# Third stage of a fused kernel: expert products in four 64x64 tiles, routing shared between two engines

### What does this kernel compute?

```python
def _L1_ffn_ref(x, router_w, router_b, expert_w, expert_b):
    B, N, D, C, E, K = (8, 4096, 64, 64, 8, 2)
    router_probs = jax.nn.softmax(x @ router_w + router_b, axis=-1)
    top_p, top_i = jax.lax.top_k(router_probs, K)
    top_p = top_p / jnp.sum(top_p, axis=-1, keepdims=True)
    expert_out = jnp.einsum('bnd,edc->bnec', x, expert_w) + expert_b
    gathered = jnp.take_along_axis(expert_out, top_i[..., None], axis=2)
    return jnp.einsum('bnk,bnkc->bnc', top_p, gathered)
...
t = t + _L1_ffn_ref(_ln_t(t), L1_ffn_router_w, L1_ffn_router_b, L1_ffn_expert_w, L1_ffn_expert_b)
```

### What was edited?

An expert's weight is now one 64x64 matrix, kept in both halves of the partitions. A step covers both halves of the tokens: four products, one for each pair of row half and column half of the array, the second half of the tokens going to the other image's partitions. The second half of `X` is copied with its images exchanged by DMA beforehand (`x_swap`), and its result is stored from `y_swap`. The gates of both token halves are packed in the two row halves, so that an expert's gates are repeated by two 64x128 products; TensorE repeats the gates of two experts and then takes the products of two. VectorE multiplies 1024 tokens at a time. The mean is taken off by TensorE with a centring matrix, ScalarE keeps the centred tokens, and GpSimd normalises them two pairs ahead. Of the 23 routing operations, which are the same as before, GpSimd does 12 (`first_rank`, `second_rank`, `gate_values`, `gate_split`) and VectorE 11, with a semaphore between any two.

```diff
+    sel = np.zeros((2, C, EXPERTS, 2, C), np.float32)
+    for part in range(3):
+        for img in range(2):
+            for e in range(EXPERTS):
+                sel[:, part * 2 * EXPERTS + img * EXPERTS + e, e, img, :] = 1.0
+    return sel.reshape(P, -1)
...
-MOE_PACK = {"w_expert": EXPERTS * 2 * C, "w_router": 2 * EXPERTS, "b_router": EXPERTS, "b_expert": 2 * C}
+MOE_PACK = {"w_expert": EXPERTS * C, "w_router": 2 * EXPERTS, "b_router": EXPERTS, "b_expert": 2 * C}
...
+    w_expert, w_router = np.tile(w_e.transpose(1, 0, 2).reshape(1, C, -1), (2, 1, 1)), np.zeros((2, C, 2, EXPERTS), np.float32)
...
+GATE_PARTS = 3
+PART_COLS = 2 * EXPERTS
+TOKENS = 3
+RING_E = 3
+RESULT_IN, LOGITS_IN, SECOND_IN, CHOICE_IN = 0, 0, 1, 3
+CENTRE_IN, VAR_IN, GATES_IN = 1, 3, 6
...
+        centre = sb("centre", [P, P])
...
+        tokens = sb("tokens", [P, TOKENS, N])
...
+        gates_t = sb("gates_t", [P, 2, HALF], BF16)
+        gated = sb("gated", [P, RING_E, 2, HALF])
+        x_swap = sb("x_swap", [P, 2, HALF])
+        y_swap = sb("y_swap", [P, 2, HALF])
+        route_ps = tmp.enter_context(nc.psum_tensor("e_route", [P, 2, HALF], F32))
+        rep_ps = [tmp.enter_context(nc.psum_tensor(f"e_rep{b}", [P, 2, HALF], F32)) for b in range(2)]
+        out_ps = tmp.enter_context(nc.psum_tensor("e_out", [P, 2, HALF], F32))
...
+        def first_value(eng, pair):
+            eng.wait_ge(s_logits_in, pair + 1)
+            eng.tensor_reduce(best[:, 0], logits[:, :, :, :], AX_X, ALU.max).then_inc(s_route, 1)
+            after(eng, pair, 1)
...
+        def first_rank(eng, pair):
+            after(eng, pair, 2)
+            eng.tensor_tensor(hit[:, :, :, :], hit[:, :, :, :], rank, ALU.mult).then_inc(s_route, 1)
...
+        def gate_split(eng, pair):
+            after(eng, pair, 18)
+            wait(eng, s_gates_ps, pair)
+            eng.tensor_copy(parts(0), gates[:, :, :, :]).then_inc(s_route, 1)
...
+                def swap_in(p):
+                    for img in range(2):
+                        sp.dma_start(x_swap[rows(1 - img), p % 2, :], k.X[rows(img), p, half_cols(1)]).then_inc(s_swapped[p % 2], 16)
+                sp.dma_start(gate_sel[:, :], dram["gate_sel"]).then_inc(s_sel, 16)
+                for p in range(2):
+                    swap_in(p)
                 y = k.out.rearrange("(p i) c h w -> i c p (h w)", i=2)
+                for p in range(PAIRS):
+                    sp.wait_ge(s_fin, p * 2 + 1)
                     for img in range(2):
+                        sp.dma_start(y[img][:, p, half_cols(0)], k.X[rows(img), p, half_cols(0)]).then_inc(s_out[p % 2], 16)
+                    sp.wait_ge(s_fin, p * 2 + 2)
+                    for img in range(2):
+                        sp.dma_start(y[img][:, p, half_cols(1)], y_swap[rows(1 - img), p % 2, :]).then_inc(s_out[p % 2], 16)
+                    if p + 2 < PAIRS:
+                        swap_in(p + 2)
...
+                def centred(p):
+                    wait(pe, s_logits_in, p)
+                    wait(pe, s_gates_t, p - 1)
                     for h in range(2):
+                        mm = pe.matmul(route_ps[:, h, :], centre[:, :], k.X[:, p, half_cols(h)], start=True, stop=True)
+                    mm.then_inc(s_mean, 1)
+                def variance(p):
+                    pe.wait_ge(s_square, p + 1)
+                    pe.wait_ge(s_kept, p + 1)
                     for h in range(2):
+                        mm = pe.matmul(route_ps[:, h, :], k.const("ln_avg"), ln_buf[:, h, :], start=True, stop=True)
+                    mm.then_inc(s_var, 1)
+                def router(p):
+                    pe.wait_ge(s_tok, p + 1)
+                    for b in range(BLK):
+                        mm = pe.matmul(route_ps[:, 0, b * 2 * EXPERTS:(b + 1) * 2 * EXPERTS], tokens[:, p % TOKENS, b * P:(b + 1) * P],
+                                       w_router[:, :], start=True, stop=True)
+                    mm.then_inc(s_logits, 1)
+                def transpose_gates(p):
+                    pe.wait_ge(s_route, (p + 1) * N_ROUTE)
+                    pe.wait_ge(s_log, min(p + 2, PAIRS))
+                    for b in range(QB_U):
+                        for x in range(2):
+                            mm = pe.matmul(route_ps[rows(x), 1, b * P:(b + 1) * P], gate_parts[:, x * QB_U + b, :], ident16[:, :],
+                                           start=True, stop=True)
+                    mm.then_inc(s_gates_ps, 1)
+                def repeat_gates(p, e):
+                    n = p * EXPERTS + e
+                    if e == 0:
+                        pe.wait_ge(s_gates_t, p + 1)
+                    wait(pe, s_gated, n - 1)
+                    for x in range(2):
+                        mm = pe.matmul(rep_ps[n % 2][:, x, :], selector[rows(x), e * P:(e + 1) * P], gates_t[rows(x), p % 2, :],
+                                       start=True, stop=True)
+                    mm.then_inc(s_rep, 1)
+                def bias(p):
+                    wait(pe, s_fin, p * 2)
+                    for part in range(3):
+                        for x in range(2):
+                            pe.matmul(out_ps[:, x, :], be_parts[rows(x), part, :], gates_t[rows(x), p % 2, :],
+                                      start=(part == 0), stop=False, skip_group_check=True)
+                def experts(p, e):
+                    n = p * EXPERTS + e
+                    pe.wait_ge(s_gated, n + 1)
                     for h in range(2):
+                        for img in range(2):
+                            mm = pe.matmul(out_ps[rows(img if h == 0 else 1 - img), h, :], w_expert[rows(img), e, :],
+                                           gated[rows(img), n % RING_E, h, :], start=False, stop=(e == EXPERTS - 1),
+                                           skip_group_check=True)
+                    mm.then_inc(s_expert, 1)
+                pe.wait_ge(s_centre, 1)
+                centred(0)
+                variance(0)
+                router(0)
+                centred(1)
+                variance(1)
+                router(1)
+                transpose_gates(0)
+                for e in range(2):
+                    repeat_gates(0, e)
+                for p in range(PAIRS):
+                    bias(p)
+                    for e in range(EXPERTS):
+                        for ahead in ((e + 2, e + 3) if e % 2 == 0 else ()):
+                            if ahead < EXPERTS:
+                                repeat_gates(p, ahead)
+                            elif p + 1 < PAIRS:
+                                repeat_gates(p + 1, ahead - EXPERTS)
+                        experts(p, e)
+                        if e == CENTRE_IN and p + 2 < PAIRS:
+                            centred(p + 2)
+                        if e == VAR_IN and p + 2 < PAIRS:
+                            variance(p + 2)
+                        if e == GATES_IN - 1 and p + 1 < PAIRS:
+                            transpose_gates(p + 1)
+                    if p + 2 < PAIRS:
+                        router(p + 2)
...
+                def square(p):
+                    act.wait_ge(s_mean, p + 1)
+                    wait(act, s_tok, p)
+                    act.activation(ln_buf[:, :, :], route_ps[:, :, :], ACT.Square).then_inc(s_square, 1)
+                def keep(p):
+                    act.activation(xc[:, :, :], route_ps[:, :, :], ACT.Copy).then_inc(s_kept, 1)
+                def rstd(p):
+                    act.wait_ge(s_var, p + 1)
+                    act.activation(ln_buf[:, :, :], route_ps[:, :, :], ACT.Ln, bias=eps[:, 0:1]).then_inc(s_log, 1)
+                    act.wait_ge(s_log, p + 1)
+                    act.activation(ln_buf[:, :, :], ln_buf[:, :, :], ACT.Exp, scale=-0.5).then_inc(s_rstd, 1)
+                def gap_exps(p):
+                    after(act, p, 9)
                     act.activation(gap_exp[:, :, :], gap[:, :, :], ACT.Exp).then_inc(s_gapexp, 1)
+                def keep_gates(p):
+                    act.wait_ge(s_gates_ps, p + 1)
+                    act.activation(gates_t[:, p % 2, :], route_ps[:, 1, :], ACT.Copy).then_inc(s_gates_t, 1)
                 act.preload_act_table_set(EXP_LN)
+                act.wait_ge(s_eps, 1)
+                square(0)
+                keep(0)
+                rstd(0)
+                square(1)
+                keep(1)
+                gap_exps(0)
+                rstd(1)
+                keep_gates(0)
+                for p in range(PAIRS - 1):
+                    if p + 2 < PAIRS:
+                        square(p + 2)
+                    gap_exps(p + 1)
+                    if p + 2 < PAIRS:
+                        keep(p + 2)
+                        rstd(p + 2)
+                    keep_gates(p + 1)
...
+                def add_router_bias(p):
+                    dve.wait_ge(s_logits, p + 1)
+                    dve.tensor_tensor(logits[:, :, :, :], route_ps[:, 0, 0:BLK * 2 * EXPERTS].rearrange("p (b i e) -> p i b e", b=BLK, i=2),
```

(266 more changed lines are left out.)

107 lines of the change are left out of this document (8 added, 99 removed).

### What does the profiler show before the change?

One profiled execution on the slowest core, in us unless ns is written; L12 is line 12 of the kernel. 1 busy time (PEld: TensorE's weight loads), 2 busy tenths in 40 slices (PEclk: granted clock), 3 DMA queues, 4 the chain that ended last, 5 costly groups with the idle time before them and its releaser, 6 DMA issues. The chain is left out here.

```text
span 2604.4 us, 50059 instructions
## 1 busy us (share of the span) xinstructions
PE 2443.6 (94%) x20488; PEld 1445.4 (55%) x20488; DVE 1672.1 (64%) x2296; ACT 1298.8 (50%) x2048; POOL 1721.3 (66%) x1003
## 2 busy tenths in 40 slices
PE   6999999999999999999999699999999999977888
PEld 3445445455455454454554377777777777753343
DVE  5766666666766666667665356766676666665666
ACT  3545555555555555554555365656665666541110
POOL 3767777777877777777778377777777777740000
PEclk9999999999999999999999799999999999998999
DMA  4000000000000000000000000000000000000000
GB/s 108 1 9 1 1 9 1 9 1 1 9 1 1 9 1 9 1 1 9 1 1 1 18 2 10 10 2 10 2 10 10 2 10 10 2 3 8 17 17 25
DMA packets 6116, 22.98 MB, mean 9 GB/s; under 512 B 1264, under 2 KB 1264, under 8 KB 5888
## 3 DMA queue, kind: packets, MB, share of 16 engines
q1 hardware_dynamic: 5600, 18.45, 2.9%
q10 hardware_dynamic: 288, 1.32, 0.2%
HBM read 11.37 MB, written 4.19 MB: 6 GB/s over the span
## 5 line engine op out<-in xcount | busy, mean ns | idle before, releaser
L436 POOL TENSOR_TENSOR sums<-sums,prob 128x1024 f32<-128x1024 f32 x384 | 922.0, 2401 | 260.3 <-ACT prob L467 229.6
L570 DVE TENSOR_REDUCE half_max<-rows 128x2 f32<-128x1024 f32 x508 | 621.9, 1224 | 360.7 <-PE rows L781 359.5
L467 ACT ACTIVATE prob<-scores 128x1024 f32<-128x1024 f32 x512 | 497.9, 1024 | 411.9 <-PE scores L805 404.6
L820 PE MATMUL o_acc<-prob,v_keys 128*64 128x512 f32 x2048 | 487.1, 597 | 0.0
L1667 POOL TENSOR_TENSOR da_mask<-consts,da_high 128x512 fp32r<-128x512 f32 x256 | 304.5, 1189 | 228.3 <-DVE da_low L1494 132.0
L1667 POOL TENSOR_TENSOR da_mask<-consts,da_low 128x512 fp32r<-128x512 f32 x256 | 295.4, 1154 | 0.0
L820 PEld LDWEIGHTS o_acc<-prob,v_keys 128*64 128x64 f32 x2048 | 142.3, 137 | 255.6 <-issue 228.5
L781 PE MATMUL rows<-k_hi,q_hi 64*128 64x512 f32 x1016 | 232.6, 454 | 20.9 <-DVE half_max L570 20.5
L781 PEld LDWEIGHTS rows<-k_hi,q_hi 64*128 64x128 f32 x1016 | 95.5, 184 | 211.6 <-issue 149.2
L436 POOL TENSOR_TENSOR sums<-prob 128x1024 f32<-128x1024 f32 x64 | 151.8, 2371 | 85.4 <-ACT prob L467 85.4
L1532 DVE TENSOR_TENSOR weights<-bank,g 128x512 f32<-128x512 f32 x256 | 159.2, 683 | 72.2 <-ACT bank L1406 69.4
(11 more groups left out here) (225 smaller groups left out, 3737.5 us busy)
## 6 DMA issues: line engine op xcount, KB each, us to landing
taps<-taps SPq DMA_DIRECT2D x16, 256.0 KB, 2.9
out_dram<-X SPq DMA_DIRECT2D x16, 256.0 KB, 3.1
X<-in_x_dram SPq DMA_DIRECT2D x6, 512.0 KB, 10.5
h_cond<-in_L_conv_q_cond_dram SPq DMA_DIRECT2D x16, 128.0 KB, 2.7
X<-in_x_dram SPq DMA_DIRECT2D x4, 256.0 KB, 4.5
h_cond<-in_L_conv_k_a_cond_dram SPq DMA_DIRECT2D x8, 128.0 KB, 2.6
h_cond<-in_L_conv_k_b_cond_dram SPq DMA_DIRECT2D x8, 128.0 KB, 2.9
mamba_weights<-in_w_mamba_dram SPq DMA_DIRECT2D x1, 977.0 KB, 16.4
```

The costliest lines, as they stand in the source:

```text
L436: pool.tensor_tensor(sums[:, u % 2, :, :], so_far, prob[:, t % RING, :, :], ALU.add).then_inc(s_sum, 1)
L467: act.activation(prob[:, t % RING, :, :], scores[t % 2][:, :, :], ACT.Exp, scale=float(C) ** -0.5).then_inc(s_exp, 1)
L570: dve.tensor_reduce(half_max[:, u % 2, :, i // 2, i % 2], rows_at(p, r)[:, :, :], AX_X, ALU.max).then_inc(s_rows_free, 1)
L820: mm = pe.matmul(o_acc[head_rows(x), :], v_keys[:, 1 - m, b, h * C:(h + 1) * C], prob[:, t % RING, x, :], start=(b == 0), stop=(b == STEPS ...
```

### What were the times without the change?

| what | value |
|---|---|
| median of three runs | 2601.19 us (2598.02 to 2604.4) |
| profiled execution, its own time | 2606.17 us |
| its span in the trace | 2604.4 us |
| busy share of the span | TensorE 94%, VectorE 64%, ScalarE 50%, GpSimd 66% |
| third stage begins (first mean product, L1816) | 2336.4 us |
| first gate product of its loop (L1847) | 2362.4 us |
| last result (L2024) begins | 2599.57 us |

### What was expected?

The prediction took TensorE to bound the third-stage loop, with VectorE mattering as much after the change; 2601 us less 86 us in the loop plus 8 us ahead of it gave 2523 us, range 2500 to 2565 us.

### Faster or slower?

The edit saved 2.9% of the run time.

The changed kernel takes 2524.32 us (median of four runs, 2523.05 to 2526.58), against 2601.74 us for the kernel before beside it: a ratio of 0.9706, 95% interval 0.9695 to 0.9718. It is 77 us faster.

A forecast was written before the change was run, and what follows sets the result against it.

The forecast's parts named there:

- Four tiles overlap: Third-stage loop: products on all four quadrants overlap, so the expert products fall from 17.4 to about 8.7 us a pair.
- The gate products fall: Third-stage loop on TensorE: the gate products fall from 5.7 to about 2.9 us a pair.
- TensorE is left with some 17 us a pair: Third-stage loop: 11.5 us a pair comes off TensorE, which leaves it some 17 us.
- VectorE needs 15 to 16 us a pair: Third-stage loop: eight products 10 to 11 us, two results of 0.69 us, half the routing about 4 us.
- GpSimd: 1.9 us for the normalisation: Third-stage loop: normalisation 1.9 us, twelve small operations some 6 us, the last gating the transposes, so each pair waits a little.
- A period of 19.5 us: Third-stage loop: one pair takes 19.5 us, saving 10.7 us a pair, 86 us in all.
- The rival: Third-stage loop: TensorE, waiting, stays at the halved clock, 34 us a pair, about 2640 us; slower given 0.06.
- The way into the loop grows by 8 us: Ahead of the third-stage loop: a second pair's normalisation stands before the first transpose, about 8 us more.
- VectorE matters as much: Third-stage loop: with TensorE down to some 17 us a pair, VectorE at 15 to 16 us matters as much.

### Why was the prediction right, and which of its steps were not?

The main cause of the 77 us is that TensorE, which bounds the loop of the third stage, now runs four 64x64 products at once, one on each quadrant (a row half with a column half of its array). With full-width products put back and the rest left as changed, the kernel took 2575.84 us instead of 2524.32, so this one part is worth 51.5 us. It is the four quadrants that count and not the smaller products: with 64x64 products on two quadrants it took 2576.87 us.

- *Four tiles overlap; the expert products fall from 17.4 to about 8.7 us a pair.* Right in size: 68.7 us for eight pairs, 8.6 each. But the tiles alone give less than this fall of 8.8 us a pair: with full-width products put back the expert products were busy 125.1 us, 15.6 a pair, and the period of a pair grew by 6.4 us. That tiles overlap was read from products of the first stage that used half the columns of the array and cost 0.24 us a pass instead of 0.54. They showed only column tiles; that row tiles combine with them was inferred, and the runs bear it out. The Trainium skill says so too (TensorEngine Tiling (Array Packing), Key Properties): different tiles can run their weight loads and products in parallel; the trace agrees, with 16 passes in 1.9 us on four quadrants. The same page of the Trainium skill (Gotcha 1: PSUM Pressure) has different row tiles unable to use one PSUM bank at the same time. Here the two images' rows write the same 512 columns of `out_ps`, in different halves of the partitions, and still overlap (0.12 us a pass, against 0.44 for one of full width); the measurement decides.
- *The gate products fall to about 2.9 us a pair.* Right: 22.7 us in all, 2.8 a pair. What this part is worth by itself was not measured.
- *TensorE is left with some 17 us a pair.* Right in size: it was busy 16.6 us in the pairs in which the clock stayed up. That was partly luck: the prediction took 11.5 us off a pair of 30.2, which gives 18.7, and named no row for the step from there to 17.
- *VectorE needs 15 to 16 us a pair.* A little high: it was busy for 13.7 to 13.8 us in each inner pair.
- *GpSimd: 1.9 us for the normalisation, some 6 us for its twelve operations, the last of which hold up the transposes.* The sizes were off, 2.35 us and about 4.4 us, and the wait was wrong: TensorE's loads for the transposes waited for GpSimd once in the whole loop, 0.8 us. The waits were elsewhere. TensorE waited 5.6 us in all for ScalarE's copy of the transposed gates and 10.4 us for VectorE's gated tokens, mostly 1.2 us a pair behind VectorE's own routing.
- *A period of 19.5 us.* The five inner periods (from one pair's result to the next) have a mean of 19.74 us, but for another reason than was given. It takes 18.50 us in the two pairs in which the clock stays up, 16.6 of work and 1.9 of waits; the rest of the mean, 1.2 us, is the clock's fall.
- *The rival: TensorE waits, stays at the halved clock, and the kernel ends at 2640 us.* It came in part. At a wait of 1.2 us the granted clock fell to 0.50 in three of the five periods, for 3.4 us twice and 6.8 us once, and these periods took 20.1 to 21.4 us. It came back to 1.00 each time with TensorE at work again, so it cost some 6 us over the five, and not the 117 us between 2523 and 2640. The loop also began at 0.50, for its first 9 us; in the kernel before it was 6 us. With five needless copies of a gate product in that wait the clock stayed at 1.00, all five took 18.50 us, and the kernel took 2519.21 us.
- *The way into the loop grows by 8 us.* Right: from 26.0 to 35.2 us, since the second pair's preparation now stands ahead of the first transposes; TensorE waits 4.7 us there for GpSimd's second normalisation.
- *VectorE matters as much.* Only as a place of waits. With GpSimd's share given back to VectorE the kernel took 2546.76 us, 22.4 us more: TensorE's waits for the gated tokens rose from 10.4 to 26.1 us, and behind the loop's start its clock was at 0.50 for 31 us instead of 14. So the shared routing is the second cause. The prediction counted work taken off TensorE and named no such waits, which came to 30.5 us in the kernel before. The two parts, undone one at a time, give 51.5 and 22.4 us; they were not undone together, so what they share was not measured.

The time of 2523 us came out to within 2 us, partly by luck, because errors cancelled: the period of 19.5 us had 2.5 us over TensorE's 17 for waits, where 1.9 us were measured, and nothing for the falls of the clock, which added 1.2 us.

### What carries over to other kernels?

Splitting a block-diagonal product paid here because its blocks were put on all four quadrants, for which the data of one half were exchanged so that the off-diagonal quadrants had work; the same blocks on the diagonal alone gained nothing (2576.87 us, against 2575.84 with full-width products). Look at the granted clock around every short wait of a loop: a wait can cost more than its length, as here, where periods with a fall behind a wait of 1.2 us were 1.6 to 2.9 us longer than those without. Moving small operations to an idle engine paid (22.4 us) where they had stood between two products of the engine that the critical one waits for.

### What was not expected of the hardware?

In all five inner periods TensorE waited 1.2 us, behind 2.9 us in which it did 16-column router products, bf16 bias products and one gate product. In three of the five the clock fell at that wait, and the 16 expert passes behind it took 3.3 to 3.6 instead of 1.9 us; in the other two it did not fall. Waits of 0.69 us, behind 16 expert passes and the transposes of the gates, showed no fall in any period. Five needless copies of a gate product in the place of the longer wait kept the clock up at no loss of time. What decides between a fall and none, and which part of the preceding work it depends on, was not tried. Such falls are not new with the change: in the loop of the kernel before the clock fell three times, for 3.4 us each.
